# Attention scores as four row tiles of 32 partitions, with replicated keys and one fixed step per unit

### What is the reference?

```python
x = x + attn(layernorm(x), Wq, Wk, Wv, Wo)                # causal, rotary positions on q and k
x = x + xattn(layernorm(x), ctx, Wq, bq, Wk, bk, Wv, bv, Wo, bo)
x = x + ffn(layernorm(x), weight, weight_scale)           # activations rounded to fp8 in blocks of 128

# both attentions: 32 query heads of 32 dimensions, 8 key heads, 4 query heads to a key head
scores = einsum('bkgqd,bkmd->bkgqm', q, k) / sqrt(32)     # attn: masked above the diagonal
out = einsum('bkgqm,bkmd->bkgqd', softmax(scores), v)
```

### What was edited?

Queries stay where the projection leaves them, four heads on four groups of 32 partitions. The keys are written to DRAM and read back onto all four groups (`keys_sb`). A score product is then a matmul over 32 partitions for each head and each of the three products of halves. The four heads write four PSUM banks (`scores`), which maxima and scores of all units share. The negated maxima enter by a matmul over one partition. The transposed maxima are negated by ScalarE, and no DMA carries queries or maxima. Each unit is one step in a fixed order on every engine; there is one bank for the weighed values and the sums, and 4 query tiles. The context and its keys are loaded and projected before x. The layer norm between the attentions goes token tile by token tile. The diff, cut to its core:

```diff
-        kst = sb("kst", [P, NKV, T], FP32R)
-        qst = [sb(f"qst{i}", [P, G, T], FP32R) for i in range(STACKS)]
+        keys_sb = sb("keys", [P, NKV, 2, T], FP32R)
+        k_tile = [sb(f"k_tile{i}", [P, 2, T], FP32R) for i in range(K_CHUNKS)]
+        q_tile = [sb(f"q_tile{i}", [P, 2, T], FP32R) for i in range(Q_TILES)]
...
+        scores = stack.enter_context(nc.psum_tensor("scores", [P, G, HALF], FP32))
+        acc = [scores[:, g, :] for g in range(G)]
+        acc += [stack.enter_context(nc.psum_tensor(f"acc{i}", [P, HALF], FP32))[:, :] for i in range(G, ACC)]
+        obank = acc[OUT_BANK][:, 0:T]
+        dbank = acc[OUT_BANK][:, T:2 * T]
+        turned = acc[0][:, 0:T]
...
+            def spread_keys(attn, i):
+
+                if attn == 1:
+                    sp.wait_ge(score_full, G * (i + 1))
+                sp.wait_ge(tile_put[i], 16 if attn == 1 else 32)
+                src = parts[K_CHUNKS * attn + i].rearrange("(g d) w t -> d g (w t)", g=G)
+                for r in range(G):
+                    dst = keys_sb[HD * r:HD * (r + 1), G * i:G * (i + 1), :, :].bitcast(FP32)
+                    sp.dma_start(dst.rearrange("d g w t -> d g (w t)"), src).then_inc(keys_in[i], 16)
...
-            def max_round(attn, u, r):
+            def group(t, g):
+                return t[HD * g:HD * (g + 1)]
+
+            def max_round(attn, u):
...
-                for h in range(2):
-                    last = nc.tensor.matmul(mbank[r % 2][:, h, 0:nk],
-                                            qst[n % STACKS][0:ROWS, 2 * hp + h, qt * P:(qt + 1) * P],
-                                            kst[0:ROWS, u, 0:nk], start=True, stop=not causal)
+                q, kk = q_tile[n % Q_TILES], keys_sb[:, u, :, :]
...
+                at_least(pe, exp_done, n)
+                for qt in range(TT):
+                    nk = (qt + 1) * P if causal else S
+                    for i, (ql, kl) in enumerate(((0, 0), (1, 0), (0, 1))):
+                        for g in range(G):
+                            last = nc.tensor.matmul(scores[:, g, S * qt:S * qt + nk], group(q[:, ql, qt * P:(qt + 1) * P], g),
+                                                    group(kk[:, kl, 0:nk], g), start=i == 0, stop=i == 2 and not causal)
...
-            def score_round(attn, u, r):
+            def score_round(attn, u):
...
-                last = nc.tensor.matmul(sbank[r % 2][:, :, q0:S], kst[0:ROWS + 1, u, kt * P:(kt + 1) * P],
-                                        qst[n % STACKS][0:ROWS + 1, 2 * hp:2 * hp + 2, q0:S],
-                                        start=True, stop=not causal)
+                q, kk = q_tile[n % Q_TILES], keys_sb[:, u, :, :]
+                pe.wait_ge(neg_done, n + 1)
+                for kt in range(2):
+                    q0 = kt * P if causal else 0
+                    dst = [scores[:, g, S * kt + q0:S * (kt + 1)] for g in range(G)]
+                    for i, (ql, kl) in enumerate(((0, 0), (1, 0), (0, 1))):
+                        for g in range(G):
+                            nc.tensor.matmul(dst[g], group(kk[:, kl, kt * P:(kt + 1) * P], g), group(q[:, ql, q0:S], g),
+                                             start=i == 0, stop=False)
+                    for g in range(G):
+                        last = nc.tensor.matmul(dst[g], ones_row[HD * g:HD * g + 1, :], mneg[HD * g:HD * g + 1, q0:S],
+                                                start=False, stop=not causal)
...
+            def attention(attn):
+                for u in range(UNITS):
+                    max_round(attn, u)
+                    if u == 0:
+                        project(f"Q{attn}.1", ht)
+                    else:
+                        pv_and_sums(attn, u - 1)
+                    if u >= 2:
+                        attention_output(attn, u - 2, 0, 0)
+                    transpose_maxima(attn, u)
+                    if u < UNITS - 2:
+                        project(f"Q{attn}.{u + 2}", ht, range(0, 2))
+                    else:
+                        attention_output(attn, 3 * (u - UNITS + 2), 1, 0)
+                    score_round(attn, u)
+                    if u < UNITS - 2:
+                        project(f"Q{attn}.{u + 2}", ht, range(2, KT))
+                    else:
+                        for k in range(1, 3):
+                            attention_output(attn, 3 * (u - UNITS + 2) + k, 1, 0)
+                    if u >= 2:
+                        attention_output(attn, u - 2, 0, 1)
...
             warm_up("before x")
-
-            pe.wait_ge(ones_row, 1)
+            pe.wait_ge(ctx_lo, 2)
+            project("K1.0", ct)
             for tt in range(TT):
                 transpose_in("x", tt)
-            warm_up("x")
-            for tt in range(2 * TT):
-                wait_drained(pe, f"x{tt}")
+            project("K1.1", ct)
...
-            timeline(0)
+                project(f"K0.{i}", ht)
+            project("Q0.0", ht)
+            for i in range(V_CHUNKS):
+                project_values(0, i, ht)
+            attention(0)
```

More of the change, by code:

```diff
@@ L52 @@
 PLACES = [f"R{i}" for i in range(RING)] + list(F_PLACE.values())
-PLACE, _ring = [], 0
+PLACE, AFTER = [], []
 for _name in CHUNK_NAMES:
+    _n = sum(p[0] == "R" for p in PLACE)
     if _name[0] == "F" and int(_name[2:]) in F_PLACE:
         PLACE.append(F_PLACE[int(_name[2:])])
+        AFTER.append("V1.1" if PLACE[-1][0] == "C" else "Q1.7")
     else:
-        PLACE.append(f"R{_ring % RING}")
-        _ring += 1
-BEFORE = [[b for b in range(c) if PLACE[b] == PLACE[c]] for c in range(CHUNKS)]
@@ L61 @@
[L61 to L71, removed]
@@ L86 @@
-MAX_BANKS, SCORE_BANKS, OUT_BANKS = (5, 4), (6, 0), (1, 7)
+        AFTER.append(GIVEN_UP[_n - RING] if _n >= RING else None)
+        PLACE.append(f"R{_n}" if _n < RING else PLACE[CHUNK[AFTER[-1]]])
+LOADS = [PLACE[:c + 1].count(PLACE[c]) for c in range(CHUNKS)]
+FREED = [n for n in GIVEN_UP if n[0] == "V" and n[3:] == "0" or n[0] == "O" and n[3:] != str(KT - 1)]
+HI_BEFORE = [["K1.0", "K1.1", "K0.0", "K0.1", "Q0.0", "V0.0", "V0.1", "Q0.1", "Q0.2"], ["Q1.0", "Q1.1", "Q1.2"]]
+HI_AT = [[["Q0.3", "Q0.4"], ["O0.0", "Q0.5"], ["O0.1", "Q0.6"], ["O0.2", "Q0.7"], ["O0.3", "O0.4"], ["O0.5", "O0.6"],
+          ["O0.7", "V1.0"], ["V1.1"]],
+         [["Q1.3", "Q1.4"], ["O1.0", "Q1.5"], ["O1.1", "Q1.6"], ["O1.2", "Q1.7"], ["O1.3", "O1.4"], ["O1.5", "O1.6"],
+          ["O1.7", "F.0"], ["F.1", "F.2"]]]
@@ L87 @@
+WARM_BANK = 6
 BANK = dict(USE_BANK)
 TURN = {n: len([m for m, b in USE_BANK[:i] if b == BANK[n]]) for i, (n, _) in enumerate(USE_BANK)}
[L91 to L106, removed]
@@ L109 @@
[L109 to L117, removed]
+TILE = {n: t for t, n in enumerate(["K1.0", "K1.1", "K0.0", "K0.1"] + [f"Q0.{u}" for u in range(UNITS)]
+                                   + [f"Q1.{u}" for u in range(UNITS)])}
@@ L118 @@
+DRAINED = {n: len([m for m, b in USE_BANK[:i + 1] if b == BANK[n] and m not in TILE])
+           for i, (n, _) in enumerate(USE_BANK)}
+Q_TILES = 4
 PHASES = {"x": 0, "h": 1, "y": 2}
-NORMS = [("x", range(TT)), ("h", range(TT))] + [("y", range(tt, tt + 1)) for tt in range(TT)]
-H_AT = [4, 7]
+NORMS = [("x", range(TT))] + [("h", range(tt, tt + 1)) for tt in range(TT)] + [("y", range(tt, tt + 1)) for tt in range(TT)]
 SECOND_HALF_AT = [0, 2]
-WARM_UP = {"before x": 62, "x": 36, "before y": 24, "y": 16}
@@ L127, in slot_task @@
[L127 to L147, removed]
+WARM_UP = {"before x": 90, "before y": 24, "y": 16}
@@ L150, in decoder_layer @@
+CONST_DMAS = 4
+CONSTS = 11
 def decoder_layer(nc, x, ctx, chunks, bq2, bk2, bv2, bo2, wf_scale, cos_t, sin_t, out):
@@ L301, in wait_drained, with wait_given_up @@
         def wait_drained(engine, use):
-            engine.wait_ge(acc_out[BANK[use]], TURN[use] + 1)
+            if use in TILE:
+                engine.wait_ge(lo_ready, TILE[use] + 1)
+            else:
+                engine.wait_ge(acc_out[BANK[use]], DRAINED[use])
+        def wait_given_up(engine, name):
+            kind, i = name.split(".")
+            if name in FREED:
+                engine.wait_ge(chunk_freed, FREED.index(name) + 1)
+            elif kind[0] == "O":
+                wait_full(engine, f"{kind}.{2 * TT - 1}")
+            else:
+                wait_full(engine, name)
         def kt_view(t, cols):
@@ L325, in split_hi, with split_lo @@
             copy(hi, raw).then_inc(hi_split[PLACE[c]], 1)
-        def split_lo(engine, tensor_tensor, c):
+        def split_lo(engine, tensor_tensor, name):
+            c = CHUNK[name]
             hi, lo = place(c)
@@ L337, in _, with load_up_to @@
             loaded = [0]
-            def load_up_to(c):
-                while loaded[0] <= min(c, CHUNKS - 1):
+            def load_up_to(name):
+                while loaded[0] <= CHUNK[name]:
                     n = loaded[0]
[L342 to L353, removed]
+                    if AFTER[n] is not None:
+                        wait_given_up(sp, AFTER[n])
```

(187 more changed lines are left out.)

515 lines of the change are left out of this document (190 added, 325 removed).

### Where does the old version spend its time?

The page is one execution under the profiler, slowest core; times in us unless marked ns, Lnnn a source line. Parts: engine busy times, 40 slices in busy tenths (PEclk is TensorE's granted clock), DMA queues, the critical chain, the costliest instruction groups (busy, mean ns, idle before and its releaser), DMA issues. The chain is left out here.

```text
span 326.4 us, 4849 instructions; the slowest of 8 cores (318.7 to 326.4 us)
## 1 busy us (share of the span) xinstructions
PE 255.0 (78%) x1898; PEld 208.3 (64%) x1898; DVE 184.3 (56%) x311; ACT 113.2 (35%) x201; POOL 151.6 (46%) x79
## 2 busy tenths in 40 slices
PE   5399827698489849999983658987757998959896
PEld 5399826586377537678983647755534655848674
DVE  4828935346969724425720323569794553799831
ACT  1452212046056432422453204444643474111010
POOL 2584741345945320005086934425271898347030
PEclk9879978589969989999998776977995899998999
DMA  7980465887443530058145556655565000300002
GB/s 183 331 289 27 149 165 181 198 203 218 138 139 106 150 131 1 4 193 259 37 126 145 177 193 205 168 161 146 157 191 192 16 1 0 131 0 0 2 17 112
DMA packets 18374, 42.75 MB, mean 131 GB/s; under 512 B 3312, under 2 KB 8880, under 8 KB 18352
## 3 DMA queue, kind: packets, MB, share of 16 engines
q1 hardware_dynamic: 17776, 41.40, 42.8%
q10 hardware_dynamic: 576, 1.05, 0.9%
HBM read 36.08 MB, written 6.29 MB: 130 GB/s over the span
## 5 line engine op out<-in xcount | busy, mean ns | idle before, releaser
L331 POOL TENSOR_TENSOR w_lo<-w_raw,w_hi 128x1024 fp32r<-128x1024 f32 x44 | 105.4, 2408 | 128.3 <-ACT w_hi L519 128.3
L792 DVE TENSOR_REDUCE mx<-acc 128x2 f32<-128x512 f32 (+1 forms) x64 | 39.1, 618 | 70.6 <-PE acc L978 35.4
L978 PE MATMUL acc<-kst,qst 96*128 96x256 f32 (+1 forms) x128 | 34.8, 345 | 30.2 <-DMA qst<-parts 21.9
L519 ACT ACTIVATE w_hi<-w_raw 128x1024 fp32r<-128x1024 f32 x44 | 45.2, 1049 | 13.7 <-DMA w_raw<-in_chunks 10.5
L978 PEld LDWEIGHTS acc<-kst,qst 96*128 96x128 f32 x128 | 26.7, 228 | 35.4 <-DMA qst<-parts 24.9
L870 PE MATMUL acc<-ht_hi,w_hi 128*128 128x256 f32 x144 | 46.9, 326 | 1.1 <-POOL w_lo L331 1.1
L871 PE MATMUL acc<-ht_hi,w_lo 128*128 128x256 f32 x144 | 44.0, 305 | 0.0
L872 PE MATMUL acc<-ht_lo,w_hi 128*128 128x256 f32 x144 | 43.7, 303 | 0.0
L1007 PE MATMUL acc<-qst,kst 97*128 97x512 f32 (+1 forms) x64 | 30.4, 479 | 12.3 <-DMA qst<-mneg 11.5
L870 PE MATMUL acc<-w_hi,on_hi 128*128 128x512 f32 x80 | 33.2, 414 | 1.5 <-DVE on_lo L670 1.5
L870 PEld LDWEIGHTS acc<-ht_hi,w_hi 128*128 128x128 f32 x144 | 31.5, 219 | 1.5 <-issue 1.3
(11 more groups left out here) (142 smaller groups left out, 460.4 us busy)
## 6 DMA issues: line engine op xcount, KB each, us to landing
w_raw<-in_chunks SPq DMA_DIRECT2D x44, 512.0 KB, 5.8
parts<-part SPq DMA_DIRECT2D x40, 128.0 KB
qst<-parts SPq DMA_DIRECT2D x16, 256.0 KB, 3.6
qst<-parts SPq DMA_DIRECT2D x16, 128.0 KB, 3.7
xres<-in_x SPq DMA_DIRECT2D x4, 256.0 KB, 4.8
kst<-parts SPq DMA_DIRECT2D x4, 256.0 KB, 3.4
c_raw_lo<-in_ctx SPq DMA_DIRECT2D x2, 512.0 KB, 6.9
out_x<-xres ACTq DMA_DIRECT2D x4, 256.0 KB, 2.0
```

Source lines behind the costliest of these rows:

```text
L331: tensor_tensor(lo, raw_place(c), hi.bitcast(FP32), ALU.subtract).then_inc(lo_split[PLACE[c]], 1)
L519: return nc.scalar.activation(dst, src, ACT.Copy)
L792: nc.vector.reduce_max(mx[n % 2][:, qt * G + 2 * hp:qt * G + 2 * hp + 2], mbank[r % 2][:, :, 0:nk], AX.X)\
L978: last = nc.tensor.matmul(mbank[r % 2][:, h, 0:nk], qst[n % STACKS][0:ROWS, 2 * hp + h, qt * P:(qt + 1) * P], kst[0:ROWS, u, 0:nk], start= ...
```

### How fast was the old version?

| | |
|---|---|
| time, median of 3 runs | 325.77 us (324.1 to 326.49) |
| profiled execution, span of its slowest core | 326.4 us |
| spans of the cores in it | 318.7 to 326.4 us |
| granted TensorE clock, slowest core | 0.890 |
| TensorE busy with matmuls | 255.0 us (78%), 1898 matmuls |
| TensorE weight loads | 208.3 us (64%) |
| VectorE, ScalarE, GpSimd busy | 184.3, 113.2, 151.6 us |
| DMA | 42.75 MB; HBM read 36.08 MB, written 6.29 MB |

### Faster or slower?

Run time went down by 10.4%.

The changed kernel takes 292.13 us, median of four runs (291.47 to 292.71), against 326.13 us of the kernel before (four runs). The ratio is 0.896, with a 95% interval of 0.888 to 0.904. In some executions of any of these kernels the cores of one die show a lower clock and the time is longer (336.8 us in one of the four): the ratios leave such executions out, and where one was the profiled one, a core of the other die is read. The profiled execution has a span of 290.0 us on its slowest core and a granted TensorE clock of 0.924 there (0.890 before).

The account below looks back on a forecast made before the run. TensorE, the engine with the most work inside the attentions, was taken to stand waiting for DMA. From 325.8 us, less 33 for transfers and 4 for keys, plus 8 for matmuls and 7 for the step: about 303 us, range 285 to 324.

Parts of the forecast that it names:

- the transfers inside each unit: Inside the attentions, TensorE's waits for DMA of query stacks (21.9 us) and negated maxima (11.5 us) vanish: 33 us off.
- Context keys at the start: Between the attentions, 48 context-key matmuls (6 us) move to the start, where TensorE waits for x: 4 us off.
- More and smaller matmuls: In each of 16 units, 56 score matmuls of 256 columns replace 12: about 0.5 us more each, 8 us added.
- the 2 us of the prediction: A second-attention unit's 12 old score matmuls, counted as about 16 times 0.12 us.
- the 14 slots: A unit's 56 score matmuls, four at a time, at 0.12 us: 1.7 us, plus up to as much for weight loads.
- four row tiles work side by side: In the score products, four row tiles were expected to run together, as column tiles of 32 do.
- value products at 1.7 us for sixteen: Profile row for sixteen matmuls on column tiles of 32, four at a time, used to price the row tiles.
- the prediction's way to the other side: Row tiles run serially: 6.7 us a unit, kernel near 370 us; slower by over 1% for any reason had chance 0.14.
- The fixed step: In each unit, maxima, transpose, negation and exponential in series, mostly covered by fill: 0.4 us a unit, 7 us added.
- The stages behind: The stretch after the second attention's last output product at 279.29 us: 47 us, taken as unchanged.

### Why was the prediction right, and where its terms were off?

The forecast was 303 us, within 285 to 324 us, by removing waits for DMA. The kernel took 292.1 us.

**The main cause: the transfers inside each unit.** The prediction took off 33 us, the time that TensorE stood for query stacks (21.9 us) and negated maxima (11.5 us) in the profile of the kernel before. It was right in cause. With only these transfers taken out of the old kernel, with its old schedule and its stacked operands, the time fell from 326.8 to 293.4 us, 33.3 us. With only the maxima's transfer of 4 KB a unit put back into the new kernel, the time rose from 292.1 to 333.2 us. How the 33.3 us divide between the two trips of the old schedule was not measured.

That the size fits to 0.3 us is partly luck. On other cores of the same profile the two waits add up to 34.3 to 39.1 us, and they were not simply taken off. On core 1, without the transfers, 38.9 us of DMA waits went and the waits for VectorE's maxima grew by 9.2 us; in return TensorE was busy for 9.2 us less with the same matmuls, at a mean granted clock of 0.930 in place of 0.905. The prediction had neither.

**Context keys at the start.** The prediction counted 4 us for taking 48 matmuls out of the middle. With the keys put back between the attentions the kernel took 294.9 us: 2.8 us. The first score product then came 1.8 us earlier, so the keys save about 4.6 us behind the start, and the start pays for a part of it.

**More and smaller matmuls, charged at 8 us: under 2 us.** The 56 score products of 32 rows take 0.91 + 1.16 = 2.07 us a unit in the second attention. The 12 products on 96 partitions took 1.96 us where the old kernel ran at full clock (0.24 us for each of four pairs for the maxima, 0.25 us for each of four products of 512 columns), close to the 2 us of the prediction. So the difference is about 0.1 us a unit, where 0.5 was charged: with four times the weight loads the 14 slots took about 0.4 us more than the 1.7 us of bare products, where up to as much again was thought possible. That four row tiles work side by side was right, though the row that it was taken from, value products at 1.7 us for sixteen, was one at 1.2 GHz. With all products on one group of 32 partitions, 24 of them took 3.16 us in place of 0.91 and the kernel 427.4 us. This was the prediction's way to the other side, sized there at 370 us; it left out that the clock would fall with it.

**The fixed step, charged at 7 us for putting the maxima, their transpose and the exponential in series: a gain instead.** In the second attention TensorE was busy for 74.3 of 74.9 us. VectorE's 2.29 us for the maxima of one unit lie under 1.8 us of value products and an output step. The old schedule without transfers needed 85.5 us for the second attention, with 19.4 us of waits for VectorE's maxima over the kernel against 4.5 us in the changed one. How much of these 10.6 us is the order of the step and how much the wider maxima instruction was not separated.

**The stages behind, taken as unchanged at 47 us: they grew to 52.4 us.** This step failed. It is not that the second attention ends earlier: in the old kernel without transfers it ended 34 us earlier too (core 1), and the stretch behind it took 46.5 us. In the new order ScalarE makes three of the last layer's eight high halves during the attention, where it made six before, and GpSimd still has five weight halves to subtract when the norm begins, against two; VectorE's short instructions last as long as these subtractions. That the order is the reason is read from the code and these counts; no run put it back. With three of the subtractions left out the kernel took 285.6 us, 6.5 us less, and the stretch 46.2 us.

Put together: 325.8 - 33.3 - 2.8 + 5.6 is 295.3 us, 3 us above the measured time. The shorter second attention, less the longer start, is the likely place of these 3 us; no run takes them apart. The prediction's terms add up to 303.8 us, 11.7 us too high: 15 us charged to the row tiles and the step and these 3 us, less the 5.6 us that it missed in the last stage and 1.2 us that it gave the keys too much.

One reading of the prediction was wrong and did not enter its sum. It put the second attention's first score product at 199.05 us; the trace has it at 180.80 us, and 199.05 us is the third unit's. So the second attention took 98.8 us before, and it lost 23.9 us, the largest part of the gain.

**The clock.** The value products, the same instructions in both kernels, were priced at 1.7 us for sixteen from a row at 1.2 GHz. In the new kernel's second attention they take 0.89 us at 2.4 GHz, and in six of its eight units the old kernel did so too. The granted clock of the second attention went from 0.84 to 1.00. This is no separate gain to add: what the run without transfers gained by its clock is already within the 33.3 us.

### What carries over to other kernels?

Where the busiest engine waits for a DMA in every unit of a loop, look first for a layout in which the data need not move. Here operands on 32-partition groups cost about 0.1 us a unit more than the stack they replaced, and all else in the rewrite came to a few us net, a shorter second attention against a longer start and a longer end. A tight fixed step had no slack even for a small transfer: 4 KB cost 1.8 us of waiting a unit (28.4 us in 16) and a lower clock behind some of the waits. When two kernels come out at the same time, compare them stage by stage before calling their parts equal. When a rewrite reorders an engine that is off the chain, list what that engine used to have finished by the start of the next stage: here three of eight high halves in place of six put GpSimd's work beside the chain that sets the end.

### What did the runs show of the hardware?

- With one row tile the clock was low although TensorE hardly paused. With all score products on one group of 32 partitions it was busy for 138.8 of 140 us, and the granted clock of that stretch was 0.75; in the next 150 us it was 0.78. With four groups it was 0.92 in the first attention and 1.00 in the second. I had expected only idle time to lower it, and the runs do not show why it fell.
- The order in which products of different row tiles are written made no difference. Three products of one head behind one another, or one of each head in turn, took 0.93 and 0.91 us for 24 (293.2 and 292.1 us for the kernel). The runs do not show how the engine reaches this.
- A VectorE instruction on one element for each partition took 2.29 us beside a GpSimd subtraction, and 0.15 to 0.21 us without it. The Trainium skill, "SBUF — State Buffer", section "Who interferes with whom", says that a VectorE instruction with two inputs in SBUF contends with a GpSimd instruction that reads SBUF, and calls the port pair that they share an exclusive lock. The trace agrees, even for an instruction of one element for each partition.
